# A state-space stage with its first weighing, normalised rows, skip term and residual sums moved between engines

**Profiler page.** One profiled execution on the slowest core, in us unless ns is written; L12 is line 12 of the kernel. 1 busy time (PEld: TensorE's weight loads), 2 busy tenths in 40 slices (PEclk: granted clock), 3 DMA queues, 4 the chain that ended last, 5 costly groups with the idle time before them and its releaser, 6 DMA issues. The chain is left out here.

```text
span 2608.7 us, 31171 instructions
## 1 busy us (share of the span) xinstructions
PE 2229.3 (85%) x8348; PEld 1337.9 (51%) x8349; DVE 1490.8 (57%) x2206; ACT 890.6 (34%) x1615; POOL 1317.6 (51%) x1094
## 2 busy tenths in 40 slices
PE   7999999997566787878878787886787999999998
PEld 3565666664233535445454544544443565666665
DVE  5212222222499899998989999899925212222222
ACT  3111222221455563545556354554423111222221
POOL 1722444443268676675857667586401722444443
PEclk9999999999777798988979898897887999999999
DMA  5323222222111111011111111111005322222222
GB/s 189 122 78 108 44 44 44 44 45 38 58 44 42 35 27 53 29 45 36 28 53 29 53 29 46 26 29 48 21 18 189 122 78 67 44 44 44 44 44 34
DMA packets 94340, 144.72 MB, mean 55 GB/s; under 512 B 13808, under 2 KB 69808, under 8 KB 91792
## 3 DMA queue, kind: packets, MB, share of 16 engines
q1 hardware_dynamic: 62800, 105.87, 12.5%
q0 software_dynamic: 31424, 37.53, 8.9%
HBM read 102.70 MB, written 40.65 MB: 55 GB/s over the span
## 5 line engine op out<-in xcount | busy, mean ns | idle before, releaser
L1011 POOL TENSOR_TENSOR b_dB<-b_dtz,b_Bn 128x512 f32<-128x512 f32 x512 | 662.3, 1298 | 377.4 <-DVE b_h L1384 310.8
L1384 DVE TENSOR_TENSOR_SCAN b_h<-b_dA,b_state,b_dB 128x512 f32<-128x512 f32 x512 | 650.1, 1270 | 23.6 <-ACT b_dA L1132 17.8
L1165 PE MATMUL b_pH<-const,b_h 128*128 128x128 f32 x2048 | 366.1, 312 | 289.2 <-DVE b_acc L1399 243.5
L1165 PEld LDWEIGHTS b_pH<-const,b_h 128*128 128x128 f32 x2048 | 266.9, 159 | 474.3 <-issue 211.0
L1132 ACT ACTIVATE b_dA<-b_dt,b_negA 128x512 f32<-128x512 f32 x512 | 350.8, 688 | 415.7 <-DVE b_h L1384 413.3
L1399 DVE SCALAR_TENSOR_TENSOR b_acc<-b_pH,b_C,b_acc 128x512 f32<-128x512 f32 x480 | 349.9, 729 | 27.2 <-PE b_pH L1165 26.4
L320 POOL DMA_INDIRECT x<-a_ys,a_slot_ids x71 | 112.5, 1585 | 153.6 <-DVE a_ys L692 141.9
L320 POOL DMA_INDIRECT out<-c_ys,c_slot_ids x71 | 112.4, 1583 | 153.4 <-DVE c_ys L692 142.0
L661 DVE TENSOR_TENSOR c_hs<-c_sg,c_pU 128x512 f32<-128x512 f32 x71 | 48.8, 688 | 238.1 <-PE c_pU L455 238.1
L661 DVE TENSOR_TENSOR a_hs<-a_sg,a_pU 128x512 f32<-128x512 f32 x71 | 48.8, 688 | 236.6 <-PE a_pU L455 236.6
L312 POOL DMA_INDIRECT c_xs<-normed_c,c_slot_ids x71 | 69.4, 978 | 155.2 <-PE c_pX L446 154.1
(11 more groups left out here) (292 smaller groups left out, 3470.4 us busy)
## 6 DMA issues: line engine op xcount, KB each, us to landing
b_Bn<-b_rows SPq DMA_DIRECT2D x128, 256.0 KB, 3.3
Wa<-moe SPq DMA_DIRECT2D x9, 1536.0 KB, 7.5
Wc<-moe SPq DMA_DIRECT2D x9, 1536.0 KB, 7.2
a_x_all<-x SPq DMA_DIRECT2D x8, 512.0 KB, 8.3
normed_a<-a_xnb SPq DMA_DIRECT2D x8, 512.0 KB, 2.9
x<-a_ys SPq DMA_DIRECT2D x16, 256.0 KB, 2.2
b_xf<-x SPq DMA_DIRECT2D x8, 512.0 KB, 4.8
b_xb<-x SPq DMA_DIRECT2D x8, 512.0 KB
```

The source lines that it names most:

```text
L1011: g.tensor_tensor(dB[:, u % B_BUFS, :], dtz[:, q, k, :], Bn[:, n % 2, :], ALU.mult).then_inc(s_dB, 1)
L1165: last = t_.transpose(bank[:, i * P:(i + 1) * P], part, ident)
L1384: v_.tensor_tensor_scan(h[:, n % H_BUFS, k, :], dA[u % A_BANKS][:, :], dB[:, u % B_BUFS, :], initial=state[:, n, k:k + 1], op0=ALU.mult, o ...
```

**Timings so far.**

| | before |
|---|---|
| median of 3 runs | 2608.53 us (2608.06 to 2610.88) |
| the profiled execution | 2610.49 us, span 2608.7 us |
| PE (TensorE) busy | 2229.3 us, 85% of the span |
| DVE (VectorE) busy | 1490.8 us, 57% |
| ACT (ScalarE) busy | 890.6 us, 34% |
| POOL (GpSimd) busy | 1317.6 us, 51% |
| first scan starts, last scan starts | 705.9 us, 1881.6 us |

**Reference program.**

```python
def _L0_attn_ref(x, ...):                       # x is _layernorm(x1); x1 is added again outside
    residual = x
    h = rmsnorm(x, norm1_w)
    z = jnp.einsum('bld,ed->ble', h, in_proj_w)
    gate = jax.nn.sigmoid(jnp.einsum('bld,ed->ble', h, gate_proj_w))
    z = z * gate
    # selective_scan: 512 channels, 16 states each
    dt = softplus(z @ dt_w.T + dt_b);  Bm, Cm = split(z @ x_proj_w.T)
    dA = jnp.exp(dt[..., None] * A);   dBz = (dt * z)[..., None] * Bm[:, :, None, :]
    h = scan(h[l] = dA[l] * h[l-1] + dBz[l])
    ssm_out = jnp.einsum('bldn,bln->bld', h, Cm) + z * Dp
    x = residual + jnp.einsum('ble,de->bld', ssm_out, out_proj_w)
    hn = rmsnorm(x, ffn_norm_w)
    return x + (silu(hn @ gate.T) * (hn @ up.T)) @ down.T
```

**Modification.** In the middle block, for each chunk: (1) the first weighing of each row tile (state 0, four slots) is done by ScalarE instead of VectorE; (2) the four normalised row tiles are made by ScalarE from a scale and a shift, with one tiny VectorE instruction for the shift, two slots later than before; (3) the skip term `z * Dp` becomes four TensorE products of a diagonal matrix with `z`, which open the accumulation that the transposes of `acc` (now products with the identity) complete, and ScalarE copies the result; (4) both residual sums become products of the identity with the rows, which open the accumulation of the output projection and of the down projection, and ScalarE copies the results. The squares are read from PSUM ahead of that copy. The output projection moves by one slot, the residual scaling by two.

```diff
+WEIGHED = UNITS - CT
...
-    "statistics": 0, "variance": 1, "pow": 2, "layernorm": 3, "ratio": 4, "front_turn": 14, "hT": 14, "gate": (16, 20, 24, 29), "in": (18, 22, 26, 31),
+    "statistics": 0, "variance": 1, "pow": 2, "shift": 3, "layernorm": 5, "ratio": 4, "front_turn": 14, "hT": 14, "gate": (16, 20, 24, 29), "in": (18, 22, 26, 31),
...
-    "z": (21, 25, 29, 32), "residual": 20, "C": 37, "C_copy": 39, "B": 33, "B_copy": 35,
+    "z": (21, 25, 29, 32), "residual": 22, "C": 37, "C_copy": 39, "B": 33, "B_copy": 35,
...
-    "sum_turn": (5, 6, 7, 8), "ssm": (10, 11, 12, 13), "out": (14, 15, 16, 17), "xa": (18, 20),
-    "back_squares": (21, 21), "base": (18, 20), "back_mean": 21, "back_rms": 21, "back_row": 24, "back_turn": 25,
+    "sum_turn": (5, 6, 7, 8), "ssm": (10, 11, 12, 13), "out": (15, 16, 17, 18), "xa": (18, 20),
+    "back_squares": (18, 20), "base": (19, 21), "back_mean": 21, "back_rms": 21, "back_row": 24, "back_turn": 25,
...
+        def taken(eng, v, c):
+            before = v // UNITS
+            v %= UNITS
+            if v < CT:
+                wait(eng, s_first, (c + before) * CT + v + 1)
+            else:
+                wait(eng, s_acc, (c + before) * WEIGHED + v - CT + 1)
...
+            for b in range(EB):
+                a.activation(skip[:, b, :], ident, ACT.Copy, scale=w["Dp"][:, b:b + 1]).then_inc(s_skip, 1)
...
+                if u == AT["layernorm"]:
+                    act.wait_ge(s_fld, 16 * (c + 1))
+                    act.wait_ge(s_nmr, c + 1)
+                    wait(act, s_hT, DC * c)
+                    wait(act, s_y, CT * c)
+                    for t in range(CT):
+                        a.activation(hrow[:, t, :], xf[:, t, :], ACT.Identity, bias=nmr[:, t:t + 1], scale=rstd[:, 1, t:t + 1]).then_inc(s_ln, 1)
...
+                for i, b in enumerate((2, 3, 0, 1)):
+                    if u == AT["ssm"][i]:
+                        act.wait_ge(s_yT, CT * (c + 1))
+                        a.activation(z[:, q, b, :], pY[b][:, :], ACT.Copy).then_inc(s_ssm, 1)
                 for i in range(2):
+                    if u == AT["x2"][i]:
+                        act.wait_ge(s_fullK[i], c * K_USES + 3 + FB)
+                        a.activation(xb[:, 2 * i:2 * i + 2, :], pK[i][:, :].rearrange("p (t d) -> p t d", t=2), ACT.Copy).then_inc(s_x2, 1)
                     if u == AT["back_squares"][i]:
-                        act.wait_ge(s_xa, 2 * c + i + 1)
+                        act.wait_ge(s_fullK[i], c * K_USES + 1)
                         for t in range(2 * i, 2 * i + 2):
                             wait(act, s_sq, c * CT + t)
-                            a.activation(sq[:, :], xa[:, t, :], ACT.Square, accum_out=ssq[:, t:t + 1]).then_inc(s_sq, 1)
+                            a.activation(sq[:, :], pK[i][:, (t % 2) * D:(t % 2 + 1) * D], ACT.Square, accum_out=ssq[:, t:t + 1]).then_inc(s_sq, 1)
+                    if u == AT["xa"][i]:
+                        a.activation(xa[:, 2 * i:2 * i + 2, :], pK[i][:, :].rearrange("p (t d) -> p t d", t=2), ACT.Copy).then_inc(s_xa, 1)
                 if u == AT["back_row"]:
                     act.wait_ge(s_rr, c + 1)
+                    act.wait_ge(s_xa, 2 * (c + 1))
...
+            def weigh_first(v, c, q):
+                act.wait_ge(s_ht, c * UNITS + v + 1)
+                act.wait_ge(s_C, c + 1)
+                if not isinstance(c, int) or c > 0:
+                    act.wait_ge(s_yT, (c - 1) * CT + v + 1)
+                a.activation(acc[:, v, :], pH[v % HT_BANKS][:, :], ACT.Copy, scale=C[:, q, v, 0:1]).then_inc(s_first, 1)
...
+                    if 0 <= u - SUM_LAG < CT:
+                        weigh_first(u - SUM_LAG, c, q)
...
+                    if has_end and u < END:
+                        back(UNITS + u, c - 2, q)
...
-                        pe.wait_ge(s_acc, UNITS * (c + 1) - CT + t + 1)
+                        pe.wait_ge(s_acc, WEIGHED * (c + 1) - CT + t + 1)
...
+                            pe.wait_ge(s_skip, EB)
+                            for b in range(EB):
+                                t_.matmul(pY[b][:, :], skip[:, b, :], z[:, q, b, :], start=True, stop=False)
                         for b in range(EB):
-                            last = t_.transpose(pY[b][:, t * P:(t + 1) * P], acc[:, t, b * P:(b + 1) * P], ident)
+                            last = t_.matmul(pY[b][:, t * P:(t + 1) * P], acc[:, t, b * P:(b + 1) * P], ident, start=False, stop=(t == CT - 1))
...
+                        pe.wait_ge(s_y, CT * (c + 1))
+                        t_.matmul(pK[t // 2][:, (t % 2) * D:(t % 2 + 1) * D], ident, yln[:, q, t, :], start=True, stop=False)
                         for d in range(EB):
                             last = t_.matmul(pK[t // 2][:, (t % 2) * D:(t % 2 + 1) * D], z[:, q, d, t * P:(t + 1) * P],
-                                             w["out_w"][:, d, :], start=(d == 0), stop=(d == EB - 1))
+                                             w["out_w"][:, d, :], start=False, stop=(d == EB - 1))
...
+                            if half == 0:
+                                pe.wait_ge(s_base, 2 * (c + 1))
+                                t_.matmul(pK[t // 2][:, (t % 2) * D:(t % 2 + 1) * D], ident, xb[:, t, :], start=True, stop=False)
                             for b in range(half * FB // 2, (half + 1) * FB // 2):
                                 m = P if b < FB - 1 else F_LAST
                                 rhs = w["fd_w"][:, b, :] if b < FB - 1 else w["fd_last"][:, :]
                                 last = t_.matmul(pK[t // 2][:, (t % 2) * D:(t % 2 + 1) * D], ff[0:m, b, t * P:(t + 1) * P],
-                                                 rhs, start=(b == 0), stop=(b == FB - 1))
+                                                 rhs, start=False, stop=(b == FB - 1))
...
-                wait(pe, s_acc, V - HT_BANKS + 1)
+                if v >= HT_BANKS or not isinstance(c, int) or c > 0:
+                    taken(pe, v - HT_BANKS, c)
...
-                if u == AT["layernorm"]:
+                if u == AT["shift"]:
                     dve.wait_ge(s_rstd, c + 1)
-                    wait(dve, s_hT, DC * c)
-                    wait(dve, s_y, CT * c)
-                    for t in range(CT):
-                        v_.tensor_scalar(hrow[:, t, :], xf[:, t, :], mv[:, t, 0:1], rstd[:, 1, t:t + 1],
-                                         ALU.subtract, ALU.mult).then_inc(s_ln, 1)
+                    wait(dve, s_ln, CT * c)
+                    v_.scalar_tensor_tensor(nmr[:, :], mv[:, :, 0], -1.0, rstd[:, 1, :], op0=ALU.mult, op1=ALU.mult).then_inc(s_nmr, 1)
...
-                for i, b in enumerate((2, 3, 0, 1)):
-                    if u == AT["ssm"][i]:
-                        dve.wait_ge(s_yT, CT * (c + 1))
-                        v_.scalar_tensor_tensor(z[:, q, b, :], z[:, q, b, :], w["Dp"][:, b:b + 1], pY[b][:, :],
-                                                op0=ALU.mult, op1=ALU.add).then_inc(s_ssm, 1)
-                for i in range(2):
-                    if u == AT["xa"][i]:
-                        dve.wait_ge(s_y, CT * (c + 1))
-                        dve.wait_ge(s_fullK[i], c * K_USES + 1)
-                        v_.tensor_tensor(xa[:, 2 * i:2 * i + 2, :], yln[:, q, 2 * i:2 * i + 2, :],
-                                         pK[i][:, :].rearrange("p (t d) -> p t d", t=2), ALU.add).then_inc(s_xa, 1)
-                    if u == AT["x2"][i]:
-                        dve.wait_ge(s_fullK[i], c * K_USES + 3 + FB)
-                        v_.tensor_tensor(xb[:, 2 * i:2 * i + 2, :], xb[:, 2 * i:2 * i + 2, :],
-                                         pK[i][:, :].rearrange("p (t d) -> p t d", t=2), ALU.add).then_inc(s_x2, 1)
...
+                if n == 0:
+                    return
                 dve.wait_ge(s_ht, V + 1)
-                C_n = C[:, q, t, n:n + 1]
-                if n == 0:
-                    if not isinstance(c, int) or c > 0:
-                        dve.wait_ge(s_yT, (c - 1) * CT + t + 1)
-                    v_.tensor_scalar(acc[:, t, :], pH[v % HT_BANKS][:, :], C_n, None, ALU.mult).then_inc(s_acc, 1)
-                else:
-                    dve.wait_ge(s_acc, V - CT + 1)
-                    v_.scalar_tensor_tensor(acc[:, t, :], pH[v % HT_BANKS][:, :], C_n, acc[:, t, :],
-                                            op0=ALU.mult, op1=ALU.add).then_inc(s_acc, 1)
+                taken(dve, v - CT, c)
+                v_.scalar_tensor_tensor(acc[:, t, :], pH[v % HT_BANKS][:, :], C[:, q, t, n:n + 1], acc[:, t, :],
+                                        op0=ALU.mult, op1=ALU.add).then_inc(s_acc, 1)
```

More of the change, by code:

```diff
@@ L802, in mamba @@
         ratio = sb("ratio", [P, CT])
+        nmr = sb("nmr", [P, CT])
         sq = sb("sq", [P, D])
@@ L807, in mamba @@
         nhalf = sb("nhalf", [P, 2, CT])
+        skip = sb("skip", [P, EB, P])
         pH = [pb(f"pH{i}") for i in range(HT_BANKS)]
@@ L883, in mamba @@
         s_acc = sem("acc")
```

(16 more changed lines are left out.)

**After the run.** Faster: a run takes 0.88% less time than it did.

The changed kernel takes 2585.61 us (median of 6 runs, 2583.8 to 2589.1), the kernel before 2608.99 us (median of 6, 2603.59 to 2614.67). The ratio is 0.9912, 95% interval 0.9897 to 0.9926: faster by 23.4 us or 0.9%. The profiled executions spanned 2582.0 and 2608.7 us.

A forecast was written before the change was run, and what follows sets the result against it. VectorE was taken to pace the middle block. From 2608.5 us, 70 us of spared work came off and 34 us came back (32 of stalls, 2 of drain), giving 2572 us, range 2542 to 2608.

The forecast's parts named there:

- the drain: After the last scans of the middle block: a longer drain was to cost 2 us.
- The main cause: Middle block: VectorE sets the pace, busy 137.15 of 150 us, so work leaving it shortens the block.
- The work spared: Middle block, VectorE: first weighing, normalised rows, skip term and residual sums leave, 82.8 us, counted as 70 us.
- The shift: Normalised rows, VectorE: eight tiny shift instructions come in, about 2 us.
- The stalls: Middle block: ScalarE's first weighing waits for TensorE's skip products, delaying decays and scans; 4 us a chunk, 32 in all.

**Why the prediction was right, and which of its terms were off.**

The prediction was 2572 us, faster with a chance of 0.84; the kernel took 2585.6 instead of 2609.0, inside the range of 2542 to 2608. Of the forecast 36 us, 23 came: VectorE was spared 10 us less than counted, its waits grew by 6 us less, and the drain by 6 us more.

**The main cause.** The state-space block runs for the most part at VectorE's pace, and the change took work off it. This held. A chunk has 64 slots, each with one scan on VectorE. From the first to the last of the 512 scans VectorE's busy time fell from 1095.2 to 1035.4 us, and the time from 1175.7 to 1141.4. With VectorE given instructions of no use in the same slots and of about the same length, while TensorE and ScalarE kept the changed order, the scans took 1204.0 us and the kernel 2650.25, slower than before by 1.6%. In slots 0 to 19 alone it was 371.8 us before, 351.5 after and 404.0 with the added work.

Not all of the 34.3 us is VectorE's spared time. Slots 20 to 31 gained 10.3 us and kept them with the useless work in place. Of these, 6.5 lie in slots 20 to 23, where VectorE waits for ScalarE's squares, before and after:

```profile
1193.51 0.17 DVE L1364 TENSOR_SCALAR b_ms<-b_ssq 128x4 f32<-128x4 f32 x1 [3.15 <-ACT b_sq L1101]
```
```profile
1177.41 0.17 DVE L1406 TENSOR_SCALAR b_ms<-b_ssq 128x4 f32<-128x4 f32 x1 [2.50 <-ACT b_sq L1134]
```

The change moved two of the four squares to an earlier slot and the residual scaling behind them; that this is what shortened the wait is read from the traces, not tested. The other 3.8 us lie in slot 25: it took 2.65 to 3.22 us in chunks 1 to 6 before, behind slots 22 to 24 at a clock of 0.50 to 0.61, and 2.43 after, behind the full clock. Slots 32 to 39 gained another 5.2 us, in chunks in which the clock fell before and not after. So the rival, that TensorE's higher clock was the gain (0.919 before, 0.944 after), can explain some 9 us of the 34.3 and not the most of it; where VectorE set the pace, the clock made no difference (slots 6 to 9 before the change took 1.83 us each at either level). Doubled transposes in the kernel before shortened slots 32 to 39 by 11.4 us and gained 2.6 in all, as they cost 8.3 us elsewhere.

There is luck in this. The 15.5 us of slots 20 to 39 were not in the prediction, whose gain was to come from VectorE's work alone. Without them the kernel would have gained about 8 us (an estimate, 23.4 less 15.5), and 2601 us would still lie in the range.

**The work spared.** The prediction counted 82.8 us off VectorE and 70 net, and inside the scans VectorE's busy time fell by 59.9. With 10 us this is the term that was off by most. The rows that went were those. But it added up durations, and VectorE's instructions overlap at their ends: in slots 8 to 10 a scan alone took 1.18 us from start to start, a scan and a weighing 1.83, and a skip instruction besides 2.49, so each instruction of 0.72 us spares 0.65. The shift was mis-sized too: about 2 us were forecast for eight, and they took 5.7, since seven of them took 0.69 to 0.81 us each and only the first 0.16.

**The stalls.** The prediction said that TensorE's skip products, behind the second residual copy, would hold up ScalarE's first weighing, and with it the decays and the scans: 4 us a chunk, 32 in all. VectorE's idle time between the first and the last scan rose by 25.6 us, waits that got shorter elsewhere set off against it, and the main mechanism is the one named. In slots 8 to 11 instructions worth about 25 us left VectorE, and these slots got 1.4 us longer. VectorE was idle for 22.9 us ahead of the scan of slot 9 alone, where it had not waited before; it waits for a decay there, the decay stands behind ScalarE's first weighing, and that waits for TensorE. With the skip products left out, 22.9 fell to 0.5 us. Slots 8 to 11 gained only 12.4 us by it, as a wait that had been hidden then came last: the scans of slots 8 to 10 ran at 1.18 us each, and VectorE stood idle for 10.9 us ahead of the scan of slot 12, whose input waits for a row of B that SyncE asks for behind the store of the second residual sum. The prediction did not have that one. Slots 16 to 19 lost about 9 us more: 4.7 us of residual additions left them and they got 4.4 longer, where ScalarE now waits for the output projection before it can square and copy. That last step is read from the trace and was not tested by itself.

**The drain.** 2 us were forecast, 8.3 came, four times as much. Once the scans are over nothing hides TensorE's work: from the last scan to the first product of the last output projection it took 19.0 us before and 25.1 after. The timeline of the changed kernel:

```profile
1848.66 1.26 DVE L1426 TENSOR_TENSOR_SCAN b_h<-b_dA,b_state,b_dB 128x512 f32<-128x512 f32 x1
...
1864.40 1.96 PE L1282 MATMUL b_pK<-b_z,b_skip 128*128 128x512 f32 x4
1866.19 1.88 PE L1282 MATMUL b_pF<-b_z,b_skip 128*128 128x512 f32 x4
1867.91 0.61 PE L1284 MATMUL b_pK<-const,b_acc 128*128 128x128 f32 x4
...
1873.79 0.70 PE L1290 MATMUL b_pK<-b_yln,const 128*128 128x256 f32 x2 [2.15 <-ACT b_z L1124]
```

The skip products are 3.5 us in a row (1864.40 to 1867.91), and the sum's products, from there to the copy at 1871.68, take 3.8 where the transposes took about 2. Ahead of them TensorE's last work for the chunk before, with three residual products in it, takes 1.5 us more; 2.2 us come behind the point where the output projection starts. The prediction priced TensorE's added work against the idle time of the steady part and forgot that the drain has none.

**What each part was worth.** With the first weighing alone put back on VectorE the kernel took 2613.0 us, 4.8 us more than the kernel before: without this part the change gains nothing. It is worth 27.4 us, of which 17.2 lie in slots 4 to 11; 10.5 lie in slots 32 to 39, where the clock fell in more chunks. With the skip term alone put back on VectorE it took 2584.8, as good as the same as the changed kernel, and that although slots 32 to 39 were 7.0 us longer with the clock: 3.5 us a chunk on TensorE cost at least as much as 2.9 us a chunk spared on VectorE. The rows and the residual sums were not tried alone.

**What the prediction did not see.** TensorE's clock has a part in how much of a saving arrives. Without the skip products the kernel should have been some 16 us faster (12.4 in slots 8 to 11, 3.4 in the drain) and was 1.2. TensorE fell to half clock (0.5 of full speed, 1.2 instead of 2.4 GHz) in slots 29 to 31 of each of the chunks 1 to 6; a gate product took 3.05 instead of 1.88 us, the work behind it was late, and slots 32 to 35 took 13.3 instead of 11.65 us. With transposes done twice, of no use but to keep TensorE busy, the same kernel took 2570.2 instead of 2584.4 us. The Trainium skill (TensorE: Matmul & The Clock Gate, Part 1) says that the default state is throttled and activity releases the throttle; the trace agrees in that the granted clock only ever stands at 0.5 or 1.0 and that it held when the lull was filled. The changed kernel was spared this fall in chunks 1 to 6, with the same lull of TensorE, 4.39 us busy of 7, as the kernel that was not. Part of its time is thus a matter of how its slots happened to lie.

**What to carry to other kernels.**

When the pacing engine is relieved, count the saving from start to start, not by durations, and slot by slot, and ask which engine becomes the slowest in that very stretch: instructions of 27.5 us left four slots here and none of it arrived, since the engine that took the work over also feeds the scan, in order, with one buffer of lead, and now waits for TensorE ahead of that. Ask too which load is hidden only by the time that you are about to save. Price work that moves to TensorE once more for the drain, where nothing hides it. And when an edit that must help does not, compare the stretches that it did not touch: the gain may be there, and lost again at a lower clock.

**What the runs showed of the hardware that was not expected.**

- Work of no use made a kernel faster: eight doubled groups of transposes a chunk, 14.2 us less. Slots 24 to 31 were granted the full clock instead of 0.89, and slots 32 to 35 took 9.6 us less; slots 36 to 39 took 6.3 us less, with slots 34 and 35 at the full clock in four chunks.
- One fall of TensorE to half clock in slots 29 to 31 cost about 1.65 us in slots 32 to 35 (13.3 against 11.65), in each of the 18 chunks from 1 to 6 where it was seen, over five traces. The place matters: in the kernel before, chunks 3 and 4 had it in slots 22 to 25 instead; slots 32 to 35 still took 11.64 and 11.65 us, and slot 25 took 3.2 us instead of 2.43.
- VectorE's instructions overlap at their ends: a weighing that lasts 0.72 us adds 0.65 to a slot (1.18 us for the scan alone, 1.83 with it).
- A VectorE instruction on 128 by 4 elements took 0.16 us in the one place where no GpSimd multiplication of 512 columns ran, and 0.69 to 0.81 us in the seven where one did:

```profile
1135.28 2.68 POOL L1027 TENSOR_TENSOR b_dB<-b_dtz,b_Bn 128x512 f32<-128x512 f32 x2
...
1137.17 0.80 DVE L1388 SCALAR_TENSOR_TENSOR b_nmr<-b_mv,b_rstd 128x4 f32<-128x4 f32 x1
```

It ends with GpSimd's (at 1137.97 us and 1137.96). The Trainium skill (GPSIMD Engine Reference, Specifications) lists the SBUF interfaces as shared with VectorE, with contention where a VectorE instruction has two SBUF inputs; this one has two, and the trace agrees.
